# Last stage of a routed-experts kernel: who adds the fourth pick and who adds x

## The chip, the cores and the metric

The kernel runs on one core of a Trainium2 chip. The metric is the device time of one execution in microseconds, taken as the median of several runs.

## What is computed

Two layers with a residual each are applied to x, 16 batches of 512 tokens of 128 numbers. The change touches only the end of the second layer: for each token the outputs of its four chosen experts are summed with the chosen experts' bias, the sum is normalised over its 128 numbers, and the result is added to x.

```python
x = x + _layernorm(_L0_attn_ref(_layernorm(x), ...))
# _L0_ffn_ref: top 4 of 16 experts by logits, softmax weights w
sel = jnp.take_along_axis(exp_out, topi[..., None], axis=2)
fused = jnp.sum(w[..., None] * sel, axis=2)
x = x + _layernorm(fused)
```

## The kernel before

All semaphores and the order of every engine's work are written out by hand; nothing is placed by a scheduler. The first stage does attention, the router and the scatter of the tokens to their experts (`dispatch`); the second runs the expert matmuls tile by tile and scatters each weighted expert row to `expert_out`, in DRAM, four rows to a token. The last stage works by batches b = 0 to 15 (`NB`), each 128 partitions by 512 columns (four token rows of 128).

- **SyncE** (SP) issues the loads of the picks, 1 MB for each batch: the four expert rows of its tokens, in buffers `picks` that lie over `rows_all`, `outs`, `spare`, `W1S` and `W2S` (L525 to L539). There are eleven buffers, so the load of batch 11 to 15 waits until batch 0 to 4 has been read by all that read it. Behind all the loads it issues the 16 stores of `X` (L540 to L542), each waiting for its batch.
- **TensorE** (PE) adds three or four of the picks into a bank of PSUM by multiplying them with the identity matrix (L1116); there are four banks in turn (`bank0`, `bank1` and two halves of `psU0`), so batch b waits for VectorE to have read batch b - 4. Each float32 matmul of 128x512 shows as two records in the trace.
- **R** holds the chosen experts' bias already. Where TensorE leaves out the fourth pick, it is added to `R` in SBUF: by VectorE for batches 0 and 1 (L1535), by GpSimd (POOL) for batches 4 to 15 (L607).
- **VectorE** (DVE) adds the bank to `R` (L1545), takes the statistics of the four token rows (L1548), and at the end of each of the groups of 4, 4, 4, 3 and 1 batches (`NORM_GROUPS`) goes through a chain of 15 short operations, each waiting for the one before it (`norm_steps`, L113 to L143), which gives scale and shift.
- **ScalarE** (ACT) applies scale and shift to `R`, 128 columns at a time (L867), and signals after each batch.
- **GpSimd** adds the normed `R` to `X` (L612), batch by batch, and SyncE stores `X`.

Of the kernel before, what the change touches and what calls it, by code (L numbers as in the profile page):

```python
# [5 lines left out]
ALU = mybir.AluOpType  # L6
# [10 lines left out]
NB, T = 16, 512  # L17
TOKENS = NB * T
BT = T // P
# [44 lines left out]

FOURTH_V = (0, 1)
FOURTH_POOL = tuple(range(4, NB))


class Signal:
# [74 lines left out]
def build(nc, x, W1, b1, w2, b2, Wc, bc, keys, fw1, fb1, fw2, fb2, rw, rb, out):  # L146
# [7 lines left out]
    with ExitStack() as ctx:  # L154
# [20 lines left out]
        with ExitStack() as work:  # L175
# [245 lines left out]
            picks_in = [sem(f"picks_in{i}") for i in range(len(picks))]  # L421
            summed = sem("summed")
            fourth_v = sem("fourth_v")
            fourth_pool = sem("fourth_pool")
            z_ready = sem("z_ready")
            z_steps = sem("z_steps")
            ln4_ready = sem("ln4_ready")
            zn_ready = sem("zn_ready")
            added = sem("added")
            stored = sem("stored")  # L430
            expert_tiles = expert_out[:, :].rearrange("(j p k) d -> p j k d", p=P, k=K)
            TSTEPS = 3
# [34 lines left out]
            with nc.Block() as block:  # L467
                @block.sync
                def _(sp):
                    def load_x(q):  # L470
                        at = slice(X_CUTS[q], X_CUTS[q + 1])
                        sp.dma_start(X[:, at, :], x_tiles[:, at, :]).then_inc(x_in[q], 16)

                    load_x(0)
                    load_x(1)
                    for m in range(GROUPS):
                        e = slice(2 * m, 2 * m + 2)
                        sp.dma_start(raw1[:, e].rearrange("p e (c d) -> p e c d", c=FC), w1_src[:, e]).then_inc(raw_in[m], 16)
                        sp.dma_start(raw2[:, e], w2_src[:, e, :]).then_inc(raw_in[m], 16)
                        if m == 3:  # L480
                            load_x(2)
                    load_x(3)
                    load_x(4)

                    def load(n, h, q):
                        sp.wait_ge(turned.sem, turned.free(n, GROUP))
                        sp.wait_ge(match_ready.sem, match_ready.free(n, GROUP))
                        at = sp.value_load(tile_tab[0:1, 1, bass.ds(n, 1)], min_val=0, max_val=E * REGION)
                        sp.dma_start(rows2[q][:], dispatch[bass.ds(at, SLOTS), :].rearrange("(h p) w -> p h w", p=P))\
                          .then_inc(rows_in[q], 16)  # L490

                    def pad(at):
                        sp.dma_start(dispatch[bass.ds(at, SLOTS), :].rearrange("(h p) w -> p h w", p=P), blank[:])\
                          .then_inc(padded, 16)

                    sp.wait_ge(tab_ready, 1)
                    for b in range(FULL_AT[0] + 1):
                        landed(sp, b)
                    at_turn = full_tiles(FULL_AT[0]) // TURN
                    for k in range(TURN):  # L500
                        load(*tile(0, k))
                    sp.wait_ge(pads_at, 1)
                    pad(E * REGION)
                    for e in range(E):
                        load(*tile(1 + e // TURN, e % TURN))
                        pad(sp.value_load(pad_at[0:1, e:e + 1], min_val=e * REGION, max_val=e * REGION + TOKENS))
                    with sp.Fori(1 + E // TURN, at_turn) as t:
                        for k in range(TURN):
                            load(*tile(t, k))
                    for b in FULL_AT[1:]:  # L510
                        landed(sp, b)
                        if b == FULL_AT[-1]:
                            break
                        for k in range(TURN):
                            load(*tile(at_turn, k))
                        at_turn += 1
                        assert at_turn * TURN <= full_tiles(b)
                    sp.wait_ge(padded, 16 * (E + 1))
                    with sp.Fori(at_turn, TILES // TURN) as t:
                        for k in range(TURN):  # L520
                            load(*tile(t, k))


                    sp.wait_ge(groups_set, 1)
                    used = sp.value_load(all_groups[0:1, 0:1], min_val=TOKENS * K // SLOTS // GROUP, max_val=TILES // GROUP)  # L525
                    for q in range(GROUP):
                        sp.wait_ge(returned[q], used * 32)
                    for b in range(NB):
                        if b == EARLY:
                            sp.wait_ge(up_psum.sem, up_psum.done(TILES - 1, 1))  # L530
                        elif b == EARLY + 4:
                            sp.wait_ge(down_psum.sem, down_psum.done(TILES - 1))
                        elif b >= len(picks):
                            sp.wait_ge(summed, b - len(picks) + 1)
                            if b - len(picks) in FOURTH_V:
                                sp.wait_ge(fourth_v, FOURTH_V.index(b - len(picks)) + 1)
                            if b - len(picks) in FOURTH_POOL:
                                sp.wait_ge(fourth_pool, FOURTH_POOL.index(b - len(picks)) + 1)
                        sp.dma_start(picks[picks_of(b)], expert_tiles[:, b * BT:(b + 1) * BT]).then_inc(picks_in[picks_of(b)], 16)  # L539
                    for b in range(NB):  # L540
                        sp.wait_ge(added, b + 1)
                        sp.dma_start(out_tiles[:, b * BT:(b + 1) * BT, :], X[:, b * BT:(b + 1) * BT, :]).then_inc(stored, 16)  # L542
                    sp.wait_ge(stored, 16 * NB)

                @block.gpsimd
                def _(pool):
# [54 lines left out]
                        for k in range(TURN):  # L601
                            send(*tile(t, k))

                    def add_fourth(b):
                        picked_up(pool, b)
                        at = slice(b * BT, (b + 1) * BT)
                        pool.tensor_tensor(R[:, at, :], R[:, at, :], picks[picks_of(b)][:, :, K - 1, :], ALU.add).then_inc(fourth_pool, 1)  # L607

                    def add_x(b):
                        pool.wait_ge(zn_ready, b + 1)  # L610
                        at = slice(b * BT, (b + 1) * BT)
                        pool.tensor_tensor(X[:, at, :], X[:, at, :], R[:, at, :], ALU.add).then_inc(added, 1)  # L612

                    pool.wait_ge(b2_ready, NB)
                    for b in range(4, 8):
                        add_fourth(b)
                    for b in range(4):
                        add_x(b)
                        add_fourth(b + 8)
                    for b in range(4, 8):  # L620
                        add_fourth(b + 8)
                        add_x(b)
                    for b in range(8, NB):
                        add_x(b)
                    for q in range(GROUP):
                        pool.wait_ge(returned[q], 32 * (TILES // GROUP))

# [244 lines left out]
                def _(pe):  # L872
# [237 lines left out]
                    for b in range(NB):  # L1110
                        picked_up(pe, b)
                        if b >= 4:
                            pe.wait_ge(z_ready, b - 3)
                        parts = K - 1 if b in FOURTH_V or b in FOURTH_POOL else K
                        for k in range(parts):
                            ins = pe.matmul(psS[b % 4], ident[:], picks[picks_of(b)][:, :, k, :], start=(k == 0), stop=(k == parts - 1))  # L1116
                        ins.then_inc(summed, 1)

                @block.vector
                def _(v):  # L1120
# [405 lines left out]
                    for k in range(TURN):  # L1526
                        if k + 2 < TURN:
                            head(*tile(LAST, k + 2))
                        split_and_choose(*tile(LAST, k))

                    v.wait_ge(b2_ready, NB)
                    for n, b in enumerate(FOURTH_V):
                        at = slice(b * BT, (b + 1) * BT)
                        picked_up(v, b)
                        v.tensor_tensor(R[:, at, :], R[:, at, :], picks[picks_of(b)][:, :, K - 1, :], ALU.add).then_inc(fourth_v, 1)  # L1535
                    c = Chain(z_steps, 0, 0)
                    for g, (b0, count) in enumerate(NORM_GROUPS):
                        for b in range(b0, b0 + count):
                            at = slice(b * BT, (b + 1) * BT)
                            if b in FOURTH_V:  # L1540
                                v.wait_ge(fourth_v, FOURTH_V.index(b) + 1)
                            if b in FOURTH_POOL:
                                v.wait_ge(fourth_pool, FOURTH_POOL.index(b) + 1)
                            v.wait_ge(summed, b + 1)
                            v.tensor_tensor(R[:, at, :], psS[b % 4], R[:, at, :], ALU.add).then_inc(z_ready, 1)  # L1545
                            v.wait_ge(z_ready, b + 1)
# [4 lines left out]
                        if g >= 2:  # L1551
                            v.wait_ge(zn_ready, sum(NORM_GROUPS[g - 2]))
                        norm_steps(v, c, zstats[:, 0:n], ln4[g % 2][:, 0, 0:n], ln4[g % 2][:, 1, 0:n], zscr[:, :, 0:n], ln4_ready,
                                   nmr2[:, b0 * BT:b0 * BT + n])

# [26 lines left out]
```

## Time and profile before

| | before |
|---|---|
| runs (us) | 880.16, 880.84, 884.67; median 880.84 |
| profiled execution: its time, its span | 880.86 us, 879.1 us |
| last stage | from 802 us of the span to its end |
| VectorE busy, 814 to 838 us | 22.64 of 24.00 us |
| TensorE busy, 814 to 838 us | 20.86 of 24.00 us |
| granted clock of TensorE, 802 to 838 us | 1.00 |

All times inside an execution are microseconds from the start of its span. The time of the profiled execution is 1.76 us more than its span. A share near the full length of a stretch means an engine that hardly waits there; which of them sets the end is read from the chain of work and from the gaps in each engine's row of instructions.

### The profile page before, as it was taken

The numbers are of one execution on the slowest core, as the hardware profiler recorded it, in microseconds if no ns is written. First come the engines' busy times: TensorE is split into PE (matmuls) and PEld (weight loads), VectorE is DVE, ScalarE is ACT, GpSimd is POOL, SyncE is SP. The second block draws the span as 40 slices with busy tenths as digits, with TensorE's granted clock in tenths as the row PEclk, the third lists the DMA queues.
The fourth block names the chain that finished last, engine by engine and source line by source line (L and its number), as shares of the span: only waits on it lengthen the run. The fifth ranks groups of instructions, "written<-read, shape, count | busy, mean of one in ns | idle before, by whom it ended". The sixth has DMA issues, their size and how long they took to land.

```text
span 879.1 us, 27064 instructions
## 1 busy us (share of the span) xinstructions
PE 739.8 (84%) x6997; PEld 573.1 (65%) x6998; DVE 730.2 (83%) x2515; ACT 602.3 (69%) x1507; POOL 594.7 (68%) x593
## 2 busy tenths in 40 slices
PE   4788888888888644999999999999999999988950
PEld 2555455545554432888888888888888898875420
DVE  5468898888888864989898999998999999985994
ACT  5655565555645431988988898888889898882252
POOL 2005777777777777777777777777777766664762
PEclk9678998899889755999999999999999999999985
DMA  9901111111111113443333323333333322257932
GB/s 274 310 3 41 58 58 58 62 57 58 59 58 62 55 57 101 141 144 123 99 97 95 98 95 96 99 96 95 99 96 96 100 89 77 73 175 264 384 95 72
DMA packets 92379, 93.83 MB, mean 107 GB/s; under 512 B 13074, under 2 KB 72059, under 8 KB 92329
## 3 DMA queue, kind: packets, MB, share of 16 engines
q1 hardware_dynamic: 74080, 57.31, 22.1%
q0 software_dynamic: 17568, 35.77, 11.1%
q8 instruction: 16, 0.26, 0.1%
q10 hardware_dynamic: 680, 0.22, 0.1%
q14 instruction: 35, 0.28, 0.1%
HBM read 50.87 MB, written 44.45 MB: 108 GB/s over the span
## 4 chain that ended last, share of the span: by engine, by line
PE 50%; DVE 22%; issue 11%; ACT 9%; POOL 3%; DMA 3%; ACTq 1%; DVEq 0%; SPq 0%; POOLq 0%
PE bank L943 6%; PE psU L1062 6%; PE psU L1064 5%; PE psU L1063 5%; PE bank L1078 5%; PE bank L1080 5%; PE bank L1082 5%; PE bank L1046 3%; POOL expert_out L581 3%; PE bank L968 2%; DMA expert_out<-xproj,back 2%; DVE outs L1251 2%; ACT outs L725 2%; DVE hT L1492 2%; ACT xT L819 2%
## 5 line engine op out<-in xcount | busy, mean ns | idle before, releaser
L581 POOL DMA_INDIRECT expert_out<-xproj,back x288 | 300.2, 1042 | 103.4 <-issue 79.4
L573 POOL DMA_INDIRECT dispatch<-rows_all,place x256 | 254.2, 993 | 99.3 <-issue 76.8
L1078 PE MATMUL bank<-W2S,hT 128*128 x1152 | 158.6, 219 | 4.9 <-issue 2.1
L1062 PE MATMUL psU<-xT,W1S 128*128 128x256 f16 x576 | 158.5, 275 | 4.1 <-issue 1.2
L1080 PE MATMUL bank<-W2S,hT 128*128 x1152 | 158.8, 219 | 0.0
L1082 PE MATMUL bank<-W2S,wctx 128*128 x1152 | 158.3, 219 | 0.0
L1063 PE MATMUL psU<-xT,W1S 128*128 128x256 f16 x576 | 157.8, 274 | 0.0
L1064 PE MATMUL psU<-xT,W1S 128*128 128x256 f16 x576 | 157.7, 274 | 0.0
L819 ACT ACTIVATE xn<-psU,b1T,unscale 128x256 f32<-128x256 f32 x288 | 139.7, 564 | 25.4 <-DVE wctx L1494 10.4
L819 ACT ACTIVATE xT<-psU,b1T,unscale 128x256 f32<-128x256 f32 x288 | 139.6, 564 | 16.8 <-issue 7.5
L1494 DVE SCALAR_TENSOR_TENSOR wctx<-xn,scales,hT 128x512 f16<-128x512 f32 x144 | 108.3, 752 | 5.1
L1494 DVE SCALAR_TENSOR_TENSOR wctx<-xT,scales,hT 128x512 f16<-128x512 f32 x144 | 108.2, 752 | 5.1
L1078 PEld LDWEIGHTS bank<-W2S,hT 128*128 128x128 f16 x1152 | 88.7, 98 | 17.6 <-issue 11.1
L835 ACT ACTIVATE xproj<-bank,meta 128x128 f32<-128x128 f32 x288 | 91.6, 380 | 5.8 <-PE bank L1082 5.8
L1082 PEld LDWEIGHTS bank<-W2S,wctx 128*128 128x128 f16 x1152 | 88.5, 98 | 0.0
L1080 PEld LDWEIGHTS bank<-W2S,hT 128*128 128x128 f16 x1152 | 85.2, 98 | 0.6
L1492 DVE TENSOR_SCALAR hT<-xn,scales 128x512 f16<-128x512 f32 x144 | 76.9, 534 | 7.2 <-ACT xn L819 3.7
L827 ACT ACTIVATE xT<-bank 128x256 f32<-128x256 f32 x144 | 57.9, 402 | 21.2 <-PE bank L1046 20.1
L1062 PEld LDWEIGHTS psU<-xT,W1S 128*128 x576 | 56.1, 97 | 25.0 <-issue 11.4
L1492 DVE TENSOR_SCALAR hT<-xT,scales 128x512 f16<-128x512 f32 x144 | 69.7, 484 | 2.8 <-PE bank L1082 2.6
L1046 PE MATMUL bank<-ident,rows 128*128 128x128 f16 x576 | 56.4, 221 | 17.9 <-issue 10.6
L1064 PEld LDWEIGHTS psU<-xT,W1S 128*128 x576 | 56.6, 98 | 7.5
(283 smaller groups left out, 1344.2 us busy)
## 6 DMA issues: line engine op xcount, KB each, us to landing
rows<-dispatch SPq DMA_DIRECT2D x144, 144.0 KB
W1S<-expert_out SPq DMA_DIRECT2D x6, 1024.0 KB, 13.0
expert_out<-xproj,back POOLq DMA_INDIRECT x288
W1S<-in_L_ffn_w_dram SPq DMA_DIRECT2D x8, 512.0 KB, 7.6
W2S<-in_L_ffn_w_dram SPq DMA_DIRECT2D x8, 512.0 KB, 8.7
dispatch<-rows_all,place POOLq DMA_INDIRECT x256, 2.3
W2S<-expert_out SPq DMA_DIRECT2D x4, 1024.0 KB, 14.6
out_dram<-X SPq DMA_DIRECT2D x16, 256.0 KB, 2.3
```

The source lines that it names most:

```text
L573: pool.indirect_dma_start(dispatch[:, :], bass.IndirectOffsetOnAxis(ap=place[u][:, j * K + k:j * K + k + 1], axis=0), rows[u][:, j, :], No ...
L581: pool.indirect_dma_start(expert_out[:, :], bass.IndirectOffsetOnAxis(ap=back[q][:, s:s + 1], axis=0), y[q][:, s, :], None, bounds_check=l ...
L819: ins = act.activation(act_h[u][:, cc, :], psU[u][:, cc, :], ACT.Gelu, bias=b1T[:, bass.ds(e * FC + cc, 1)], scale=unscale[:, 0:1])
L835: ins = act.activation(y[q][:, s, :], psY[s][:, 0:D], ACT.Copy, scale=meta[q][:, 2 * s + 1:2 * s + 2])
L1062: pe.matmul(psU[u][:, cc, :], wh, hi, start=True, stop=False)
L1063: pe.matmul(psU[u][:, cc, :], wh, lo, start=False, stop=False)
L1064: ins = pe.matmul(psU[u][:, cc, :], wl, hi, start=False, stop=True)
L1078: pe.matmul(psY[s][:, 0:D], h_hi[u][:, cc, rows_of[s]], wh, start=(cc == 0), stop=False)
L1080: pe.matmul(psY[s][:, 0:D], h_hi[u][:, cc, rows_of[s]], wl, start=False, stop=False)
L1082: ins = pe.matmul(psY[s][:, 0:D], h_lo[u][:, cc, rows_of[s]], wh, start=False, stop=(cc == FC - 1))
L1492: v.tensor_scalar(h_hi[u][:, s, :], act_h[u][:, s, :], scales[:, 2:3], None, ALU.mult).then_inc(c.sem, c.step())
L1494: v.scalar_tensor_tensor(h_lo[u][:, s, :], act_h[u][:, s, :], scales[:, 2:3], h_hi[u][:, s, :], ALU.mult, ALU.subtract).then_inc(h_ready.s ...
```

## The change

`FOURTH_V`, the batches whose fourth pick VectorE adds, grows from 0 and 1 to ten batches; `FOURTH_POOL` goes away. TensorE adds all four picks of the other six (3, 5, 7, 9, 11, 13); before, it did so for 2 and 3. VectorE's fourth add stands right ahead of its sum of the same batch. GpSimd only adds `R` to `X`, for batches 0 to 11; VectorE does so for 12 to 15 (`LATE_X`), behind everything else that it does.

```diff
-FOURTH_V = (0, 1)
-FOURTH_POOL = tuple(range(4, NB))
+FOURTH_V = (0, 1, 2, 4, 6, 8, 10, 12, 14, 15)
+LATE_X = (12, 13, 14, 15)
...
                             if b - len(picks) in FOURTH_V:
                                 sp.wait_ge(fourth_v, FOURTH_V.index(b - len(picks)) + 1)
-                            if b - len(picks) in FOURTH_POOL:
-                                sp.wait_ge(fourth_pool, FOURTH_POOL.index(b - len(picks)) + 1)
...
                     for b in range(NB):
-                        sp.wait_ge(added, b + 1)
+                        if b in LATE_X:
+                            sp.wait_ge(added_late, LATE_X.index(b) + 1)
+                        else:
+                            sp.wait_ge(added, b + 1)
...
-                    pool.wait_ge(b2_ready, NB)
-                    for b in range(4, 8):
-                        add_fourth(b)
-                    for b in range(4):
-                        add_x(b)
-                        add_fourth(b + 8)
-                    for b in range(4, 8):
-                        add_fourth(b + 8)
-                        add_x(b)
-                    for b in range(8, NB):
-                        add_x(b)
+                    for b in range(NB):
+                        if b not in LATE_X:
+                            at = slice(b * BT, (b + 1) * BT)
+                            pool.wait_ge(zn_ready, b + 1)
+                            pool.tensor_tensor(X[:, at, :], X[:, at, :], R[:, at, :], ALU.add).then_inc(added, 1)
...
-                        parts = K - 1 if b in FOURTH_V or b in FOURTH_POOL else K
+                        parts = K - 1 if b in FOURTH_V else K
...
+                    def add_x(b):
+                        if b in LATE_X:
+                            at = slice(b * BT, (b + 1) * BT)
+                            v.wait_ge(zn_ready, b + 1)
+                            v.tensor_tensor(X[:, at, :], X[:, at, :], R[:, at, :], ALU.add).then_inc(added_late, 1)
...
-                    for n, b in enumerate(FOURTH_V):
-                        at = slice(b * BT, (b + 1) * BT)
-                        picked_up(v, b)
-                        v.tensor_tensor(R[:, at, :], R[:, at, :], picks[picks_of(b)][:, :, K - 1, :], ALU.add).then_inc(fourth_v, 1)
...
                             if b in FOURTH_V:
+                                picked_up(v, b)
+                                v.tensor_tensor(R[:, at, :], R[:, at, :], picks[picks_of(b)][:, :, K - 1, :], ALU.add).then_inc(fourth_v, 1)
                                 v.wait_ge(fourth_v, FOURTH_V.index(b) + 1)
-                            if b in FOURTH_POOL:
-                                v.wait_ge(fourth_pool, FOURTH_POOL.index(b) + 1)
...
+                    for b in LATE_X:
+                        add_x(b)
```

On VectorE, batches 4 to 7 stood like this before (each pair of rows is one batch):

```order
L1545 TENSOR_TENSOR R<-bank0,R 128x512
L1548 BN_STATS zstats<-R 128x6 x4
L1545 TENSOR_TENSOR R<-bank1,R 128x512
L1548 BN_STATS zstats<-R 128x6 x4
L1545 TENSOR_TENSOR R<-psU0,R 128x512
L1548 BN_STATS zstats<-R 128x6 x4
```

After the change, the same place on VectorE, with L1529 for the add of the fourth pick, L1532 for the sum and L1535 for the statistics:

```order
L1529 TENSOR_TENSOR R<-R,W1S 128x512
L1532 TENSOR_TENSOR R<-bank0,R 128x512
L1535 BN_STATS zstats<-R 128x6 x4
L1532 TENSOR_TENSOR R<-bank1,R 128x512
L1535 BN_STATS zstats<-R 128x6 x4
L1529 TENSOR_TENSOR R<-R,W1S 128x512
L1532 TENSOR_TENSOR R<-psU0,R 128x512
L1535 BN_STATS zstats<-R 128x6 x4
```

Two adds of a fourth pick (batches 4 and 6) have come between the sums; the pair for batch 7 follows in both without one.

TensorE's matmuls of batches 2 to 8 before, with the number of matmuls at the end of each row:

```order
L1116 MATMUL psU0<-spare,ident 128x512 x4
L1116 MATMUL psU0<-W1S,ident 128x512 x4
L1116 MATMUL bank0<-W1S,ident 128x512 x3
L1116 MATMUL bank1<-W1S,ident 128x512 x3
L1116 MATMUL psU0<-W1S,ident 128x512 x3
L1116 MATMUL psU0<-W2S,ident 128x512 x3
L1116 MATMUL bank0<-W2S,ident 128x512 x3
```

The same seven batches after the change:

```order
L1101 MATMUL psU0<-spare,ident 128x512 x3
L1101 MATMUL psU0<-W1S,ident 128x512 x4
L1101 MATMUL bank0<-W1S,ident 128x512 x3
L1101 MATMUL bank1<-W1S,ident 128x512 x4
L1101 MATMUL psU0<-W1S,ident 128x512 x3
L1101 MATMUL psU0<-W2S,ident 128x512 x4
L1101 MATMUL bank0<-W2S,ident 128x512 x3
```

Batch 2 has one matmul less, and from batch 5 on every odd batch up to 13 has one more.

On GpSimd the last stage's work began like this before (L607 adds a fourth pick, L612 adds to `X`):

```order
L607 TENSOR_TENSOR R<-R,W1S 128x512 x3
L607 TENSOR_TENSOR R<-R,W2S 128x512
L612 TENSOR_TENSOR X<-X,R 128x512
L607 TENSOR_TENSOR R<-R,W2S 128x512
L612 TENSOR_TENSOR X<-X,R 128x512
```

The whole of it after the change, from the end of the loop over the expert tiles on:

```order
L601 REGISTER_ALU
L601 COMPARE_AND_BRANCH
L609 ISA
L609 TENSOR_TENSOR X<-X,R 128x512 x12
L467 UNCONDITIONAL_BRANCH
```

Of 28 adds on GpSimd 12 are left, all of them behind ScalarE's signal.

## Rows read from the trace of the kernel before

**Rows 1.** Busy time of each engine in five stretches of the last stage.

```profile
core 0: us, PE busy (x) PEld busy (x) DVE busy (x) ACT busy (x) POOL busy (x), PEclk, DMA share, GB/s
802.00:814.00 12.00, 12.00 (x32) 5.40 (x30) 4.69 (x15) 0.63 (x2) 3.94 (x4) 1.00 1.05 373
814.00:838.00 24.00, 20.86 (x49) 8.93 (x47) 22.64 (x56) 6.59 (x17) 15.99 (x13) 1.00 1.00 358
838.00:850.00 12.00, 11.61 (x23) 5.07 (x24) 11.38 (x34) 5.94 (x16) 8.63 (x7) 0.86 0.31 89
```

**Rows 2.** Chain that ended last, in order of time: start, us, what.

```profile
802.18 5.21 PE bank L1116 x12
807.39 6.88 PE psU L1116 x16
...
868.75 1.26 POOL X L612
```

**Rows 3.** VectorE in order of time: start, us, operation [idle before it].

```profile
800.22 0.69 DVE L1535 TENSOR_TENSOR R<-R,rows_all 128x512 f32<-128x512 f32 x1
...
815.02 0.87 DVE L1548 BATCH_NORM_STATS2 zstats<-R 128x6 f32<-128x128 f32 x4
815.92 0.19 DVE L113 SCALAR_TENSOR_TENSOR zscr<-zstats 128x16 f32<-128x16 f32 x1
...
816.34 1.21 DVE L117 SCALAR_TENSOR_TENSOR zscr<-zscr 128x16 f32<-128x16 f32 x1
...
821.26 0.17 DVE L126 SCALAR_TENSOR_TENSOR zscr<-zscr 128x16 f32<-128x16 f32 x1
...
822.81 0.68 DVE L1545 TENSOR_TENSOR R<-bank,R 128x512 f32<-128x512 f32 x1
...
824.32 0.67 DVE L1545 TENSOR_TENSOR R<-bank,R 128x512 f32<-128x512 f32 x1
825.02 0.87 DVE L1548 BATCH_NORM_STATS2 zstats<-R 128x6 f32<-128x128 f32 x4
```

**Rows 4.** GpSimd in order of time, columns as in Rows 3.

```profile
816.26 3.70 POOL L607 TENSOR_TENSOR R<-R,W1S 128x512 f32<-128x512 f32 x3 [9.35 <-issue]
...
824.65 1.27 POOL L612 TENSOR_TENSOR X<-X,R 128x512 f32<-128x512 f32 x1 [3.47 <-ACT R L867]
...
852.11 1.27 POOL L612 TENSOR_TENSOR X<-X,R 128x512 f32<-128x512 f32 x1 [4.08 <-ACT R L867]
853.65 1.27 POOL L612 TENSOR_TENSOR X<-X,R 128x512 f32<-128x512 f32 x1 [0.27 <-ACT R L867]
```

**Rows 5.** TensorE in order of time around its wait.

```profile
838.39 4.23 PE L1116 MATMUL bank<-outs,ident 128*128 128x512 f32 x6 [3.53 <-DVE R L1545]
```

**Rows 6.** ScalarE in order of time: first and last two groups.

```profile
822.93 6.26 ACT L867 ACTIVATE R<-R,ln 128x128 f32<-128x128 f32 x16 [20.08 <-DVE ln L143]
...
859.72 4.72 ACT L867 ACTIVATE R<-R,ln 128x128 f32<-128x128 f32 x12 [3.07 <-DVE ln L143]
867.03 1.65 ACT L867 ACTIVATE R<-R,ln 128x128 f32<-128x128 f32 x4 [2.59 <-DVE ln L143]
```

**Rows 7.** VectorE in the last two groups.

```profile
854.96 0.18 DVE L113 SCALAR_TENSOR_TENSOR zscr<-zstats 128x12 f32<-128x12 f32 x1
...
856.93 1.11 DVE L124 SCALAR_TENSOR_TENSOR zscr<-zscr 128x12 f32<-128x12 f32 x1
...
859.60 0.68 DVE L1545 TENSOR_TENSOR R<-psU,R 128x512 f32<-128x512 f32 x1
860.32 0.87 DVE L1548 BATCH_NORM_STATS2 zstats<-R 128x6 f32<-128x128 f32 x4
861.29 0.17 DVE L113 SCALAR_TENSOR_TENSOR zscr<-zstats 128x4 f32<-128x4 f32 x1
```

**Rows 8.** SyncE's loads of batches 14 and 15: durations, starts, time to landing.

```profile
L539 SPq DMA_DIRECT2D W1S<-expert_out x2: 2529/2552/2575, 818.9 to 821.5; - x2
...
DMA to landing us min/median/max: 14.2/14.2/14.3
```

More of the change, by code:

```diff
@@ L423, in build @@
             fourth_v = sem("fourth_v")
-            fourth_pool = sem("fourth_pool")
             z_ready = sem("z_ready")
@@ L429, in build @@
             added = sem("added")
+            added_late = sem("added_late")
             stored = sem("stored")
@@ L602, in _ @@
                             send(*tile(t, k))
-                    def add_fourth(b):
-                        picked_up(pool, b)
-                        at = slice(b * BT, (b + 1) * BT)
[L607 to L612, printed above, removed]
-                    pool.wait_ge(b2_ready, NB)
-                    for b in range(4, 8):
-                        add_fourth(b)
-                    for b in range(4):
-                        add_x(b)
-                        add_fourth(b + 8)
-                    for b in range(4, 8):
-                        add_fourth(b + 8)
-                        add_x(b)
-                    for b in range(8, NB):
-                        add_x(b)
+                    for b in range(NB):
[3 more added lines that the diff above has]
+                            pool.tensor_tensor(X[:, at, :], X[:, at, :], R[:, at, :], ALU.add).then_inc(added, 1)
                     for q in range(GROUP):
@@ L1529, in _ @@
                         split_and_choose(*tile(LAST, k))
+                    def add_x(b):
[3 more added lines that the diff above has]
+                            v.tensor_tensor(X[:, at, :], X[:, at, :], R[:, at, :], ALU.add).then_inc(added_late, 1)
                     v.wait_ge(b2_ready, NB)
-                    for n, b in enumerate(FOURTH_V):
-                        at = slice(b * BT, (b + 1) * BT)
-                        picked_up(v, b)
-                        v.tensor_tensor(R[:, at, :], R[:, at, :], picks[picks_of(b)][:, :, K - 1, :], ALU.add).then_inc(fourth_v, 1)
                     c = Chain(z_steps, 0, 0)
```

## The prediction, made before the changed kernel ran

> **What bounds the kernel now.** I read the table of stretches first, then the chain that ended last, then each engine's instructions in order of time.
>
> The table says that from 802 to 814 us TensorE has no gap (12.00 of 12.00) while VectorE works less than half of the time, and that from 814 to 838 VectorE has hardly one (22.64 of 24.00) while TensorE has [rows 1]. The chain agrees: it runs through TensorE's sums from 802.18 to 807.39 + 6.88 = 814.27 us and later through VectorE [rows 2]. It ends in GpSimd's last add to x at 868.75, which takes 1.26 us; from its end, 870.01, to the end of the span at 879.1 are 9.09 us of storing and closing.
>
> Now look inside VectorE's work. A short operation of the chain of 15 takes 0.17 us at 821.26 but 1.21 us at 816.34, on the same 16 columns [rows 3]. Between these two starts lie four operations of the chain (L117, L119, L121, L124) in 4.92 us, 1.23 us each. In that time GpSimd adds fourth picks without a gap, three in 3.70 us, 1.23 us each as well [rows 4]: VectorE gets in one operation at each boundary between two adds. The sum out of PSUM is not held: 0.67 us at 824.32 and its statistics at 825.02, with an add of GpSimd running from 824.65 to 825.92 [rows 3, 4]. So what VectorE loses, it loses in the chains: 815.92 to 822.81 us is 6.89 for the first, and the last two, with 12 and 4 columns, still have such operations (1.11 us at 856.93) [rows 7].
>
> The Trainium skill has a rule for this ("SBUF — State Buffer", section "Who interferes with whom"): a VectorE instruction with two SBUF inputs and a GpSimd instruction that reads SBUF share an interface, and the one that comes second is blocked until the other is done. By that rule the trace agrees, 1.21 us against 0.17 us, and the sum with one input in PSUM stays at 0.67 us.
>
> **The prices, from the rows.**
> - Matmul: 16 records in 6.88 us are 0.43 us each [rows 2]. A matmul of 128x512 is two records, 0.86 us.
> - VectorE's sum: 0.71 us to its statistics; sum and statistics 824.32 - 822.81 = 1.51 us; from statistics to the chain 815.92 - 815.02 = 0.90 us [rows 3], 861.29 - 860.32 = 0.97 us in the last group [rows 7].
> - Chain of 16 columns: 822.81 - 815.92 = 6.89 us with four held operations [rows 3]. Each held one costs 1.21 - 0.17, and taken out at 1.02 us each that leaves 2.81 us. Chain of 12: 859.60 - 854.96 = 4.64 us, two held (L117, and L124 with its 1.11 us against 0.17), leaves 2.76. Chain of 4: 867.03 - 861.29 = 5.74 us to ScalarE's start [rows 6, 7], three held ones (L117, L121, L128) at about 1 us each out of it, leaves 2.7, and 0.1 less to VectorE's next operation.
> - Fourth add on VectorE: 0.69 us at 800.22, with GpSimd adding nothing [rows 3]; 0.72 us with the wait for its end ahead of the sum.
> - ScalarE starts 0.12 us behind the chain, takes 6.26 us for 4 batches, 4.72 for 3, 1.65 for 1 [rows 6]. GpSimd's first add starts 1.72 us behind ScalarE's start (824.65 - 822.93), the next ones 1.54 us apart (853.65 - 852.11) [rows 4, 6].
>
> **The change part by part.**
>
> *GpSimd loses 16 of 28 adds.* The twelve fourth adds fill the time in which VectorE goes through its chains. What is left follows ScalarE, so it runs while VectorE is at the sums of the next group, which GpSimd does not hold up.
>
> *TensorE* has 54 matmuls for the 50 before, 13, 14, 14, 10 and 3 by group where there were 14, 12, 12, 9 and 3. Batch 3 is ready at 802.18 + 13 x 0.86 = 813.36 us, 0.9 us earlier than 814.27. Batch 11 is the 41st matmul: 837.44. Batch 14 is the 51st: 846.04, and 15 the 54th: 848.62. That holds if TensorE never waits: VectorE must have read batch b - 4, which the schedule below gives with some 5 us to spare at the closest.
>
> *VectorE, first group.* The fourth adds of 0 to 2 fall in its waits for TensorE and cost nothing (each would cost 0.72 us). Sum of batch 3 at 813.38, statistics, chain from 814.99 to 817.8 us, against 822.81 before: GpSimd has nothing to add yet.
>
> *Second group.* Fourth add, sum and statistics of batch 4, sum and statistics of 5, fourth of 6: VectorE needs 4 x 1.51 + 2 x 0.72 = 7.5 us, TensorE 12.0 us. So TensorE is the bound. GpSimd's adds of batches 0 to 3 run from 819.6 to 825.5. They may hold the fourth add of batch 6 by up to 1.2 us, which the wait for batch 7 (825.40) takes up. The chain starts at 827.0 with GpSimd idle.
>
> *Third group*, the same: sum of batch 11 at 837.5, chain from 839.1 to 841.9 us. ScalarE starts at 842.0, GpSimd's adds of 8 to 11 start at 843.7, 845.3, 846.8 and 848.3, and the last ends at 849.6.
>
> *Fourth group.* Fourth of 12 to 842.6, its sum and statistics to 844.1, batch 13 (ready 843.46) to 845.7. The fourth of 14 meets GpSimd's add of 845.3 to 846.6; no row of before has a VectorE operation of 512 columns with two SBUF inputs beside a GpSimd add. Its bounds: 0.69 us as in the row without one, or held to the boundary and then 0.69 us, as the short operations are. I take the held price, since the short ones have the same two inputs and are held nearly every time: ends 847.3; sum and statistics, chain ready at 849.0. There GpSimd's last add holds it until 849.6 or so, and the chain of 12 ends at 852.5.
>
> *Fifth group.* Fourth add 0.72, sum 0.71, statistics 0.97: 854.9 us; chain of 4, 2.6 us, with GpSimd idle: 857.5. ScalarE is at group four from 852.6 to 857.3, then at batch 15 from 857.6 to 859.3.
>
> *The four late adds to x.* They stand behind the last chain, at 857.5, 858.1, 858.7, and the last waits for ScalarE until 859.3 and ends at 860.0 (0.69 us, for 1.26 on GpSimd). Nothing on VectorE is behind them; the stores on SyncE are.
>
> *SyncE.* The load of batch 15 now waits for VectorE's fourth add of batch 4, behind the first chain: 818.6 us. It was issued at 821.5 anyway, because each issue takes 2.5 us, and landed 14.2 us later at 835.7 [rows 8]; TensorE wants it at 846.0. Nothing.
>
> **The sum.** GpSimd's last add ended at 870.01, VectorE's will at 860.0: 10.0 us less. Span 879.1 - 10.0 = 869.1, and with the 1.76 us around the span 870.9 us. The profiled execution's 880.86 us is the median of the runs shown (880.84), so no correction.
>
> **Rivals.**
> - *GpSimd and VectorE still collide, and more than I count.* The two-input adds of 512 columns are now VectorE's own, ten of them. If a fourth add of VectorE holds GpSimd in turn for its 0.69 us, GpSimd's last add moves to 850.3 and all behind it by 0.7: 871.6. If three more short operations in the fourth chain are held, 1.0 us each as before, it is 874 to 874.5. For it: rows of the chain at 1.21 us. Against: the adds of GpSimd come 1.54 us apart with 0.27 us between, and end before most chains begin. The Trainium skill ("SBUF — State Buffer", the same section) speaks for this rival: whichever of the two engines starts first keeps the interface for its whole instruction, so the blocking goes both ways.
> - *No collision at all*, the fourth add of 14 unhindered and the fourth chain too: chain at 848.1, ends 850.9, ScalarE's batch 15 ends at 857.7, last add 858.4: 869.3 us.
> - *The other side: TensorE falls to its lower clock.* It becomes the bound in two groups, and has a row where its price shows: behind a wait of 3.53 us six records took 4.23 us [rows 5], where 12 took 5.21 [rows 2], so some 0.55 us more for each matmul; the granted clock from 838 to 850 is 0.86 on average, between full speed (2.4 GHz) and half of it [rows 1]. It decides from 10.0 / 0.55 = 18 matmuls on; with all 41 from batch 4 on it is 870.9 + 22 = 893 us, slower than before. Against it: the clock is 1.00 from 802 to 838, and fell only behind a wait that the new order has no room for.
> - *A late load:* SyncE could hold the load of batch 15, and every store behind it. It would have to start after 846.0 - 14.2 = 831.8 to cost anything, and the wait for the fourth add of batch 4 ends 13 us ahead of that.
> - *The gain is given back in part:* the stores of 12 to 15 come within 2.5 us of each other instead of 1.5 us apart and more; up to 1 us.
>
> **How the numbers follow.** My forecast, 869.5 to 872.5 us: 0.58. More collisions (or late stores), 872.5 to 875: 0.16. None, or a shorter path than I see, below 869.5: 0.13. A gain that goes for the most part, to TensorE's clock or to something that no row shows: 0.08 for 876.4 to 885.2, 0.05 for above. What a measurement can tell from no change is about 0.5%, 4.4 us, so the forecast is far outside. The range from 868.2 to 874.5 holds the forecast, the case without collisions and most of that with more of them, some 0.83. Faster 0.87, same 0.08, slower 0.05.
>
> **What would show it.** In the first chain every operation at 0.17 to 0.2 us and ScalarE's first group at about 818 us instead of 822.93. TensorE without a gap from 802 to 848.6, clock 1.00, and VectorE waiting for it at batches 7 and 11. GpSimd with 12 adds and idle in the chains of groups one to three and five. ScalarE's third group at 842, the fourth at 852.6. The last instruction an add on VectorE at 859.3 us. Wrong would be: chain operations of 1.2 us in groups two or three, fourth adds above 2 us, or TensorE waiting for VectorE behind batch 8.

## The result: 1.7% faster, more than forecast

| | before | changed |
|---|---|---|
| median of the runs shown with the result (us) | 880.78 | 867.22 |
| lowest to highest (us) | 880.16 to 884.67 | 864.77 to 867.67 |
| profiled execution: time, span (us) | 880.86, 879.1 | 867.67, 865.9 |
| ratio to before, 95% interval | | 0.9828, 0.9801 to 0.9855 |

The forecast was 870.9 us in a range from 868.2 to 874.5. The measured median lies below the range; the gain is 13.6 us where 9.9 were forecast. The ratio is the recorded one, with its interval; the quotient of the two medians, 0.9846, lies inside that interval. It is clear of no change, and under 2%.

**From where the times are counted.** The changed kernel's last stage began later than that of before, at 804.42 us instead of 802.02, though nothing ahead of it was changed. In the traces of this study TensorE's first sum starts anywhere between 799.8 and 805.1 us. So below I mostly count from the start of TensorE's first sum to the end of the span: 77.1 us before (879.1 - 802.02), 61.5 us after (865.9 - 804.42), 15.6 us less, where I had forecast 10.0.

The table of stretches of the changed kernel, which answers to [rows 1]:

```profile
core 0: us, PE busy (x) PEld busy (x) DVE busy (x) ACT busy (x) POOL busy (x), PEclk, DMA share, GB/s
814.00:838.00 24.00, 24.00 (x58) 10.61 (x57) 20.21 (x71) 11.85 (x31) 8.54 (x7) 1.00 1.06 383
838.00:850.00 12.00, 12.00 (x30) 5.30 (x29) 10.54 (x38) 6.18 (x17) 5.14 (x5) 1.00 0.48 139
```

TensorE now has no gap in either stretch, at clock 1.00, where it had 20.86 of 24.00 us in the first of them and a clock of 0.86 in the second. GpSimd is busy for 8.54 us of the first where it was for 15.99. The chain that ended last now runs through TensorE to 839.84 us:

```profile
804.58 5.21 PE bank L1101 x12
809.79 6.01 PE psU L1101 x14
...
833.82 6.02 PE psU L1101 x14
839.87 0.70 DVE R L1532
...
859.80 2.41 DVE X L1520 x4
```

VectorE in order of time, as in [rows 3] and [rows 7]: the first chain of 15 short operations, the fourth add of batch 14, the start of the fourth chain and the late adds to x.

```profile
817.46 0.19 DVE L113 SCALAR_TENSOR_TENSOR zscr<-zstats 128x16 f32<-128x16 f32 x1
...
817.88 0.17 DVE L117 SCALAR_TENSOR_TENSOR zscr<-zscr 128x16 f32<-128x16 f32 x1
...
820.27 0.69 DVE L1529 TENSOR_TENSOR R<-R,W1S 128x512 f32<-128x512 f32 x1
...
848.11 1.48 DVE L1529 TENSOR_TENSOR R<-R,W1S 128x512 f32<-128x512 f32 x1
849.62 0.69 DVE L1532 TENSOR_TENSOR R<-psU,R 128x512 f32<-128x512 f32 x1
...
851.32 0.82 DVE L113 SCALAR_TENSOR_TENSOR zscr<-zstats 128x12 f32<-128x12 f32 x1
...
859.72 2.49 DVE L1520 TENSOR_TENSOR X<-X,R 128x512 f32<-128x512 f32 x4
```

The same L117 that took 1.21 us takes 0.17, and the first chain 820.27 - 817.46 = 2.81 us in place of 6.89. GpSimd beside it, as in [rows 4]:

```profile
822.12 1.27 POOL L609 TENSOR_TENSOR X<-X,R 128x512 f32<-128x512 f32 x1 [12.79 <-ACT R L852]
...
849.30 2.80 POOL L609 TENSOR_TENSOR X<-X,R 128x512 f32<-128x512 f32 x2 [0.26 <-ACT R L852]
```

Its last add ends at 852.1, ten microseconds ahead of VectorE's, which ends at 859.72 + 2.49 = 862.21. From there to the end of the span are 3.69 us. Before they were 9.09. This is the surprise. It stands in the instructions of the line that closes the program (L467 in both), which the prediction did not use. There an engine's queue has a q behind its name, and the columns are the durations in ns and the starts in us. DRAIN is an instruction that every engine has once in the closing; SyncE's EVENT_SEMAPHORE behind it is among the last records of the span. The kernel before:

```profile
L467 POOLq DRAIN  x1: 9817/9817/9817, 869.0 to 869.0; - x1
L467 SPq DRAIN  x1: 7/7/7, 872.5 to 872.5; - x1
L467 SPq EVENT_SEMAPHORE  x1: 17/17/17, 879.0 to 879.0; - x1
```

The changed kernel:

```profile
L467 POOLq DRAIN  x1: 9814/9814/9814, 851.1 to 851.1; - x1
L467 SPq DRAIN  x1: 7/7/7, 865.7 to 865.7; - x1
L467 SPq EVENT_SEMAPHORE  x1: 17/17/17, 865.8 to 865.8; - x1
```

Before, SyncE had seen its last store land by 872.5 us, and then waited 6.5 us for the others. GpSimd's DRAIN, 9.8 us long, ran until 869.0 + 9.8 = 878.8. After, the same DRAIN ends at 860.9, hidden behind VectorE's last work, and the end follows the last store.

The storing itself became longer. From the end of the last add to SyncE's DRAIN are 872.5 - 870.01 = 2.5 us before and 865.7 - 862.21 = 3.5 us after. The last four stores of the changed kernel are issued within 1.8 us, and the last lands 3.2 us after its issue; before, each took 2.3.

```profile
L543 SPq DMA_DIRECT2D out_dram<-X x4: 372/372/487, 860.4 to 862.2; - x4
...
DMA to landing us min/median/max: 2.3/2.8/3.2
```

### The profile page after: what moved, and what is told of

Same layout as the page of the kernel before. It is cut to its first block, busy times and chain, and to the rows that moved or that the text cites. A ratio compares the mean times of both kernels' runs of the same rounds, so it can differ in the third digit from the quotient of the medians.

```text
span 865.9 us, 27072 instructions
## 1 busy us (share of the span) xinstructions
PE 741.9 (86%) x7005; PEld 574.6 (66%) x7006; DVE 722.5 (83%) x2527; ACT 602.6 (70%) x1507; POOL 577.9 (67%) x577
## 4 chain that ended last, share of the span: by engine, by line
PE 45%; DVE 20%; issue 13%; ACT 9%; POOL 8%; DMA 4%; ACTq 1%; DVEq 0%; SPq 0%; POOLq 0%
PE bank L928 7%; POOL expert_out L582 6%; PE psU L1047 5%; PE psU L1049 4%; PE psU L1048 4%; PE bank L1063 4%; PE bank L1065 4%; PE bank L1067 4%; DMA expert_out<-xproj,back 3%; PE bank L953 2%; PE psU L1101 2%; DVE outs L1236 2%; PE bank L1031 2%; ACT outs L710 2%; PE bank L1101 2%
## 5 line engine op out<-in xcount | busy, mean ns | idle before, releaser
L574 POOL DMA_INDIRECT dispatch<-rows_all,place x256 | 255.8, 999 | 99.4 <-issue 77.1
```

The lines of the kernel that those rows point to most:

```text
L574: pool.indirect_dma_start(dispatch[:, :], bass.IndirectOffsetOnAxis(ap=place[u][:, j * K + k:j * K + k + 1], axis=0), rows[u][:, j, :], No ...
```

## The experiments

Times from the start of TensorE's first sum to the end of the span, each from one trace; the medians are of all the runs of that kernel in its group. The kernel before, run beside them, had a median of 882.18 us beside e1 to e4, 882.30 beside e5 to e8, 881.53 (one run) beside e9 and e10, and 882.29 beside e11 and e12, so a median below is to be held against that and not against 880.78.

| kernel | first sum | end of span | between | median (us) |
|---|---|---|---|---|
| before | 802.02 | 879.1 | 77.1 | 880.78 |
| changed | 804.42 | 865.9 | 61.5 | 867.22 |
| e1, GpSimd held | 802.84 | 869.9 | 67.1 | 871.64 |
| e2, last add on GpSimd | 803.79 | 871.3 | 67.5 | 873.85 |
| e3, before, x15 on VectorE | 805.06 | 878.0 | 72.9 | 878.49 |
| e4, ScalarE held | 802.98 | 864.4 | 61.4 | 867.78 |
| e5, before, late adds | 804.72 | 873.0 | 68.3 | 872.27 |
| e6, new fourths alone | 802.00 | 871.9 | 69.9 | 874.96 |
| e7, other split | 799.77 | 859.7 | 59.9 | 864.38 |
| e8, GpSimd adds 3 and 5 | 802.96 | 865.4 | 62.4 | 865.18 |
| e9, GpSimd reads | 801.33 | 864.3 | 63.0 | 866.07 (one run) |
| e10, GpSimd writes | 801.78 | 865.3 | 63.5 | 867.04 (one run) |
| e11, five late adds | 801.25 | 861.1 | 59.9 | 864.13 |
| e12, changed again | 802.31 | 863.8 | 61.5 | 865.21 |

### e1 and e4: hold one engine back, with no work

My theory after the trace: GpSimd's DRAIN is a fixed piece of its closing, and sets the end when GpSimd is late. The rival: the end has to do with the last add itself.

```diff
+                    pool.wait_ge(added_late, len(LATE_X))
                     for q in range(GROUP):
                         pool.wait_ge(returned[q], 32 * (TILES // GROUP))
```

> The changed kernel, with one wait more: GpSimd, with no further work, waits for VectorE's four late adds before it ends. Theory (GpSimd's closing DRAIN, 9.81 us long in both traces, is what set the end before, and it starts when GpSimd has nothing left): the DRAIN starts at some 862.3 us instead of 851.1 and the span ends 5 to 6 us later than the changed kernel's 865.9, 871 to 872 us; time some 872.5 us. Rival (the end is a fixed time behind the last store, or the DRAIN's length is the work of GpSimd's own last add): no change, 865.9 us, DRAIN short.

e4 has the same wait at the end of ScalarE's code instead.

> Control for e1: the changed kernel with the same extra wait on ScalarE instead of GpSimd. Theory (only GpSimd has a long DRAIN; ScalarE's DRAIN is 1.67 us and overlaps its last operations): no change, span 865.9 us within the 2 to 3 us by which executions differ. Rival (any engine that is held late costs its closing time): some us more.

e1's closing line:

```profile
L467 POOLq DRAIN  x1: 8809/8809/8809, 860.8 to 860.8; - x1
L467 SPq DRAIN  x1: 7/7/7, 864.1 to 864.1; - x1
L467 SPq EVENT_SEMAPHORE  x1: 17/17/17, 869.8 to 869.8; - x1
```

GpSimd did no more than in the changed kernel, and its DRAIN still took 8.81 us, from 860.8 to 869.6, after some 10 us in which it only waited. The stage took 67.1 us, 5.6 more. With ScalarE held it took 61.4, no more than without. So the 8.8 us belong to GpSimd's end and not to its last add, and ScalarE, held in the same way, has no such price; the other engines were not held. The two traces above fit: 9.81 us less what was left of the last add (1.0 us from 851.1 to 852.1) is 8.81, and in e2, e3, e5 and e7 too GpSimd's DRAIN ends 8.8 us behind its last add. What it does in that time is open. The evidence lies in the traces: in whole time e1's ratio to before, 0.9891 (0.9831 to 0.9951), does not stand clear of the changed kernel's 0.9828 (0.9801 to 0.9855), while e2's below, 0.9911 (0.9881 to 0.9942), does.

### e2 and e3: which engine does the last add

e2 is the changed kernel with `LATE_X = (12, 13, 14)`; GpSimd does batch 15. e3 is the kernel before with batch 15 on VectorE.

> The changed kernel with batch 15's add to x back on GpSimd, batches 12 to 14 still on VectorE. Theory (closing DRAIN): last add ends 0.6 us later and is followed by 8.8 us as before: span some 871.6 us, 5.7 us more than the changed kernel. Rival (end follows the last store at 3.7 us behind the last add): 0.6 us more, 866.5 us.

> The kernel before with one edit: batch 15's add to x on VectorE, behind its last chain. Theory (closing DRAIN): VectorE's add ends at some 869.4 and the store 3.7 us later, 873.1; GpSimd's last add is batch 14's, ends at 865.8 and its DRAIN at 874.6: span 874.6 us, 4.5 us less. Rival (fixed 9.1 us behind the last add): 878.5 us, 0.6 us less.

e2's last add and DRAIN:

```profile
860.93 1.26 POOL L609 TENSOR_TENSOR X<-X,R 128x512 f32<-128x512 f32 x1 [9.45 <-ACT R L852]
...
L467 POOLq DRAIN  x1: 9811/9811/9811, 861.2 to 861.2; - x1
```

It takes 67.5 us, 6.0 more than the changed kernel, as the theory had it (5.7); the rival said 0.6. Spans were to be 871.6 and 866.5, and it was 871.3. e3 takes 72.9, 4.2 less than before (theory 4.5, rival 0.6): GpSimd's DRAIN after batch 14 is then what ends last, at 867.9 + 9.83 = 877.7 with SyncE done at 875.0. Its span is 3.4 us above my number; 3.0 of them come from its stage, which began that much later.

### e5 and e6: each half of the change alone

```diff
# e5, on the kernel before: VectorE's late adds, all fourth adds as they were
+LATE_X = (12, 13, 14, 15)
...
                     for b in range(8, NB):
-                        add_x(b)
+                        if b not in LATE_X:
+                            add_x(b)
...
# e6, on the changed kernel
-LATE_X = (12, 13, 14, 15)
+LATE_X = ()
```

> The kernel before with the late adds alone: batches 12 to 15 added to x by VectorE behind its last chain, all fourth adds as before. Counted from the start of TensorE's first sum (before: 802.0 to the end at 879.1, 77.1 us): the three adds of GpSimd that held the last chain are gone (3 us), the last add is 0.7 us shorter, and the end follows the store at 3.7 us in place of GpSimd's DRAIN at 9.1: 5.4. Theory: 77.1 - 8.5 = 68.6 us. Rival (the late adds only matter by the DRAIN): 71 to 71.7 us.

> The other half alone: the new split of the fourth adds, with all adds to x on GpSimd. The changed kernel takes 61.5 us from TensorE's first sum to the end. Theory: GpSimd's adds of 12 to 14 hold 2 operations of the last chain (2 us) and GpSimd's last add and DRAIN stand at the end (0.6 + 5.4 us): 69 to 70 us. Rival (fourth adds were all of the gain): 62 us.

The late adds alone take 8.8 us off (68.3), the new split of the fourth adds alone 7.2 (69.9), both as the theories had it (68.6, and 69 to 70) and not as the rivals did (71 and more, and 62). Together that would be 16.0; the change gives 15.6. So neither half hides the other. Of the late adds' 8.8 us, 5.7 are the end behind the last add, 3.4 us in e5 where it was 9.1 with GpSimd's DRAIN, and 3.0 are the last chain, in which GpSimd's adds of 12 to 14 no longer hold anything. e6 shows these holds, on a chain of 4 columns, with GpSimd's adds of batches 13 and 14 beside it:

```profile
855.79 1.15 DVE L119 SCALAR_TENSOR_TENSOR zscr<-zscr 128x4 f32<-128x4 f32 x1
856.97 0.17 DVE L121 TENSOR_SCALAR zscr<-zscr 128x4 int32<-128x4 int32 x1
...
857.37 1.11 DVE L126 SCALAR_TENSOR_TENSOR zscr<-zscr 128x4 f32<-128x4 f32 x1
```

```profile
855.66 1.26 POOL L609 TENSOR_TENSOR X<-X,R 128x512 f32<-128x512 f32 x1 [0.27 <-ACT R L852]
857.20 1.27 POOL L609 TENSOR_TENSOR X<-X,R 128x512 f32<-128x512 f32 x1 [0.28 <-ACT R L852]
```

### e9 and e10: what of GpSimd's work holds VectorE

The changed kernel with useless work on GpSimd beside the first chain, in tiles that nothing reads any more.

```diff
+                    pool.wait_ge(z_ready, 4)
+                    for at in (xn1_2[:, 0], xn1_2[:, 1], xT_2[:, 0], xT_2[:, 1]):
+                        pool.tensor_tensor(at, at, at, ALU.add)      # e9
+                    for at in [t[:, u] for t in (xn1_2, xT_2, hT_2, wctx_2) for u in range(2)]:
+                        pool.memset(at, 0.0)                          # e10 instead
```

> The changed kernel, with four adds of 128x512 on GpSimd, on tiles that nothing uses any more, started at VectorE's sum of batch 3 so that they run beside the first chain. Theory (a GpSimd operation that reads SBUF holds every two-input operation of the chain): four or so of the chain's 15 operations at 1.2 us, all others at 0.17, the sums out of PSUM at 0.7. Rival (in the kernel before it was the DMA traffic or the buffers added that slowed the chain): 0.17 us throughout.

> The same place with eight memsets of 128x512 on GpSimd, which write SBUF and read nothing. Theory (it is the read interface that the two-input operations share with GpSimd): the 14 operations with two SBUF inputs stay at 0.17 us; the one with a single input, L121, may be held for the rest of a memset. Rival (any work of GpSimd holds VectorE): one operation held for each memset.

e9, GpSimd's first pair and VectorE's chain:

```profile
815.77 2.03 POOL L607 TENSOR_TENSOR xn<-xn 128x512 f32<-128x512 f32 x2 [9.54 <-issue]
```

```profile
815.63 0.18 DVE L126 SCALAR_TENSOR_TENSOR zscr<-zscr 128x16 f32<-128x16 f32 x1
815.85 0.99 DVE L128 SCALAR_TENSOR_TENSOR zscr<-zscr 128x16 f32<-128x16 f32 x1
...
818.87 0.96 DVE L134 SCALAR_TENSOR_TENSOR zscr<-zscr 128x16 f32<-128x16 f32 x1
819.87 0.18 DVE L136 SCALAR_TENSOR_TENSOR ln<-zscr 128x16 f32<-128x16 f32 x1
```

Four operations are held, one for each add, at 0.96 to 0.99 us, about the length of these adds, which follow each other every 1.0 us where the kernel's own do so every 1.23. The buffers are others, and DMA carried the same (385 and 388 GB/s in 814 to 817 and 817 to 820 us, 384 and 387 in e12, where nothing is held), so it is the adds. In e10 the same operations stand beside memsets of 0.53 us:

```profile
815.45 0.18 DVE L119 SCALAR_TENSOR_TENSOR zscr<-zscr 128x16 f32<-128x16 f32 x1
815.66 0.23 DVE L121 TENSOR_SCALAR zscr<-zscr 128x16 int32<-128x16 int32 x1
```

The two-input operations stay at 0.17 to 0.18 us, and the one with a single input takes 0.23. The Trainium skill ("SBUF — State Buffer", section "Who interferes with whom") says that a two-input VectorE instruction collides with a GpSimd instruction that reads SBUF and not with one that only writes it; the two runs agree with it on both counts. The rival, one held operation for each memset, is out.

One of the held operations of the kernel before is not of this kind. L121 has a single input in SBUF, and beside GpSimd's adds it took 1.19 us in the first chain and 1.28 us in the last, at 862.99:

```profile
818.82 1.19 DVE L121 TENSOR_SCALAR zscr<-zscr 128x16 int32<-128x16 int32 x1
```

e9's adds came too late to meet L121, so no run here tests why it is held; the prediction counts it among the held ones and gives no reason of its own for it.

e9 missed its place in part: its adds came only after the chain was half through, because of something that had not been in my expectation. GpSimd's idle time before its first add is 9.54 us with nothing to wait for. e10's memsets lay beside the whole chain, and show where that time sits:

```profile
814.87 0.99 POOL L607 MEMSET xT<- 128x512 f32 x2
...
825.12 3.71 POOL L612 TENSOR_TENSOR X<-X,R 128x512 f32<-128x512 f32 x3 [7.36 <-issue]
```

Memsets go ahead at once, and behind them GpSimd's first add waits 7.36 us. In the changed kernel that time is hidden in the wait for ScalarE (12.79 us).

### e7, e8 and e11: better splits

```diff
# e7 and e11
-FOURTH_V = (0, 1, 2, 4, 6, 8, 10, 12, 14, 15)
+FOURTH_V = (0, 1, 2, 3, 4, 6, 8, 10, 12)
# e11 as well
-LATE_X = (12, 13, 14, 15)
+LATE_X = (11, 12, 13, 14, 15)
# e8
+FOURTH_V = (0, 1, 2, 4, 6, 8, 10, 12)
+FOURTH_POOL = (3, 5)        # added by GpSimd before its first add to x
```

> A better split: VectorE adds the fourth pick of batches 0, 1, 2, 3, 4, 6, 8, 10 and 12, TensorE of 5, 7, 9, 11, 13, 14 and 15. Batch 3's add falls in a wait of VectorE (1.76 us), so TensorE's stream is one matmul shorter where it is the bound (0.86 us); without the fourth add of 14 nothing is held by GpSimd there (0.5 us), and that of 15 goes to TensorE, which has ended (0.72 us). From TensorE's first sum to the end: 61.5 - 2.1 = 59.4 us. Rival (TensorE's two extra matmuls at the end come too late for VectorE): 60.6 us or more.

> As e7, and GpSimd, which has nothing to add until ScalarE's first group, adds the fourth picks of batches 3 and 5 first. Theory: both end before VectorE's first chain starts, so they hold nothing but a fourth add of VectorE that has time, and TensorE has one matmul less in the second group: 0.8 us less than e7, 58.6 us. Rival (they collide with the fourth adds of VectorE or with the first chain, or wait for the pick of batch 5): no less than e7.

> The split of e7, and batch 11's add to x too on VectorE, behind its last chain. In e7 GpSimd's add of batch 11 held the first operation of the fourth chain for 1.12 us in place of 0.17. Theory: without it everything behind starts 0.9 us earlier, and the fifth late add costs 0.6 us but for the most part while VectorE would wait for ScalarE: 0.7 us less than e7, 59.2 us from TensorE's first sum to the end, 2.3 us less than the changed kernel. Rival (the fifth add stands on the path in full, or TensorE's last sums come too late): no less than e7's 59.9 us.

> The changed kernel as it is, beside e11 on the same chip, for a comparison of the two by time. Theory: 61.5 us from TensorE's first sum to the end as in its first trace, and a median some 2 us above e11's, with the start of the last stage differing by up to 3 us between executions. Rival (the first trace was a lucky one): 63 us or more.

e7 took 59.9 us, 1.6 less than the changed kernel (2.1 expected, the rival had 0.9 or less). e8 lost: 62.4 us. It ran into those 9 us:

```profile
817.08 2.48 POOL L613 TENSOR_TENSOR R<-R,W1S 128x512 f32<-128x512 f32 x2 [9.21 <-issue]
```

```profile
818.37 0.69 DVE L1543 TENSOR_TENSOR R<-psU,R 128x512 f32<-128x512 f32 x1 [5.75 <-POOL R L613]
```

GpSimd could not start before 817.08, and VectorE waited 5.75 us for the fourth pick of batch 3, which TensorE would have added in 0.86. Neither of my two accounts of e8 had that: its rival came out by another cause than the ones it named.

e11 took 59.9 us, its rival's number. VectorE's last add did end 0.7 us sooner (55.9 us behind the first sum, 56.5 in e7), but five stores came at once and the end followed after 4.0 us instead of 3.4. In time e11 and the changed kernel, on one chip with five rounds, can't be told apart: 864.13 against 865.21 us, ratios to before 0.9808 (0.9779 to 0.9836) and 0.9811 (0.9782 to 0.9839). e12, the changed kernel once more, took 61.5 us in the stage again, so that number repeats; the 1.6 us by which e7 and e11 are shorter show in the stage alone.

## Why the prediction missed

By its own steps, with 2.4 us added for the later start of the stage where a time of the changed trace is compared:

- *What bounds the kernel now:* right as to the chains and GpSimd (e9, e10). **Wrong as to the tail:** "from its end, 870.01, to the end of the span at 879.1 are 9.09 us of storing and closing". I took the 9.09 us for a constant behind the last add, whichever engine does it. Only 2.5 of it were storing; for 6.5 more SyncE waited for GpSimd's DRAIN, which ends 8.8 us behind GpSimd's last add, and the change takes that wait off the path. Behind the changed kernel's last add come 3.69 us. This is the step that failed, 9.09 - 3.69 = 5.4 us of the sum.
- *GpSimd loses 16 of 28 adds:* right. In the changed kernel no operation of the first three chains is held, and the first takes 2.81 us as forecast, against 6.89.
- *TensorE:* right. No gap, 0.86 us for each matmul; batch 11's sum on VectorE at 839.87, forecast 837.5 + 2.4.
- *The fourth adds:* those of batches 6, 10 and 14 were held, 1.47 or 1.48 us each; I had taken the held price for the one on the path. The one of 14 ended at 849.6, forecast 847.3 + 2.4. The fourth chain's first operation was held too, 0.82 us in place of 0.17, and the chain ended at 854.70, forecast 852.5 + 2.4.
- *The late adds:* last add ends at 862.21, forecast 860.0 + 2.4 = 862.4.
- *SyncE:* TensorE never waited for a pick. But the late stores did have their price: 3.5 us of storing for 2.5, the full 1 us that the rivals named and the sum left out. It hid that much of the other error, so the wait that the sum kept was 6.4 us too long and the storing 1.0 too short. e11 with five late stores paid 0.6 more than e7 with four.
- *Rivals:* VectorE's fourth adds held GpSimd in turn, but by little: the longest of its adds took 1.42 us for 1.27. TensorE's clock stayed at 1.00 until its last sum, so the case that ends on the slower side never came near.

The path to the last add was thus forecast within 0.2 us of 57.8, and the end within 5.6. The late start of the profiled execution hid 2.4 us of that: without it the miss would have been plainer, at some 865.3 us. Why the start of the stage moves by up to 5 us between executions was not looked into.

The sum went wrong because I read "the end" as a length and not as a wait. SyncE's rows, done with its last store at 872.5 and released at 879.0, stand in the trace of the kernel before, and none of the rivals asked who releases it.

## What to carry to other kernels

Read the closing line of a trace as a stage of its own: which engine's DRAIN ends last there, and when its own work ended. Give the last work to an engine whose closing is short. In this kernel GpSimd's last work has to end 8.8 us before the last store has landed, some 5 us before the end of VectorE's last add; it ended 10 us before. Last stores that come close together have a price too, 1.0 us here. Put GpSimd's elementwise work where VectorE reads PSUM or takes statistics, and not beside a chain of short operations out of SBUF, of which each can wait for a whole add.

## What the runs showed of the hardware

- GpSimd's DRAIN at the end of the program: 9.81 to 9.84 us when it begins 1 us before the end of its last add, 8.81 us when GpSimd had been idle (e1). ScalarE's and VectorE's: 0.2 to 2.0 us, ending with their last work, and 0.01 us for ScalarE when it had been idle (e4). TensorE's: 7.5 to 7.9 us, also ending with its last matmul (843.1 to 851.0 in the changed kernel).
- GpSimd's first add after its indirect DMAs comes 9.1 to 10.3 us later (before, e3, e5, e8, e9), behind two MODIFY_POOL_CONFIG; behind memsets 7.36 us, with two MODIFY_POOL_CONFIG there as well (e10). The Trainium skill ("GPSIMD Engine Reference", section "2.1 Instruction dispatch") tells of some 6 us for the first call of freshly loaded code, with no instruction in the profile; here the gap is longer, and the measured 7.4 to 10.3 us decide. That loading code fills the gap is not shown by a run.
- A VectorE operation of 512 columns with two SBUF inputs beside a GpSimd add: 1.47 us for 0.69, when the add had 0.92 us left at its start (changed, 824.00).
